# A new table of steps for the odd jobs of a fused attention and mixture-of-experts kernel

## The edit

It changes only constants. The second transposes of x and the first query projection now share step 1; the second query projection moves to step 2 and the second half of the values to step 8. The reciprocals of the denominators go from step 4 to 6, their store from 6 to 7, their load from 10 to 8, the division from 12 to 16. Projection, layer norm, the transposes of its result and the router follow one to three steps later, the rank at step 31 instead of 28. Two units of the row maxima move within their group: from steps 4 and 6 (its last place) to steps 5 and 6 (its middle place).

```diff
--- before.py
+++ after.py
@@ -37,43 +37,43 @@
 LAST_UNIT = [max(u for u, unit in enumerate(SUNITS) if unit[0] == s) for s in range(NT)]
 
 SLOT_X = (0, 1)
-SLOT_Q = (2, 3)
-SLOT_V = (5, 7)
+SLOT_Q = (1, 2)
+SLOT_V = (5, 8)
 SLOT_K = (6, 7)
 SLOT_X_OUT = (0, 1)
-SLOT_ROPE_Q = (2, 3)
+SLOT_ROPE_Q = (1, 2)
 SLOT_ROPE_K = (6, 7)
-SLOT_VALUES = (5, 6)
-SLOT_ROTATE = (3, 7)
+SLOT_VALUES = (5, 7)
+SLOT_ROTATE = (2, 7)
 SLOT_FIRST = (4, 9)
 SLOT_REST = (4, 9)
 SLOT_SECOND = (5, 10)
 SLOT_LAST = (5, 11)
 SLOT_WRITE = (7, 12)
-SLOT_DEN = 2
-SLOT_RECIP = 4
-SLOT_REC_OUT = 6
-SLOT_REC_IN = 10
+SLOT_DEN = 3
+SLOT_RECIP = 6
+SLOT_REC_OUT = 7
+SLOT_REC_IN = 8
 SLOT_NUM = 9
-SLOT_DIVIDE = 12
-SLOT_PROJECT = (15, 16)
-SLOT_ADD = (15, 16)
-SLOT_STATS = (16, 17)
-SLOT_RSQRT = 20
-SLOT_MEAN = 20
-SLOT_NORM = 22
-SLOT_STORE = 21
-SLOT_X1 = (24, 25)
-SLOT_X1_OUT = (24, 25)
-SLOT_SPLIT = 26
-SLOT_LOWER = 29
-SLOT_ROUTER = 26
-SLOT_ROUTER_IN = 26
-SLOT_CHOICE = (26, 27)
-SLOT_MASK = 27
-SLOT_RANK = 28
-SLOT_RANK_IN = 28
-SLOT_EXP = 28
+SLOT_DIVIDE = 16
+SLOT_PROJECT = (18, 19)
+SLOT_ADD = (18, 19)
+SLOT_STATS = (19, 20)
+SLOT_RSQRT = 21
+SLOT_MEAN = 21
+SLOT_NORM = 23
+SLOT_STORE = 22
+SLOT_X1 = (25, 26)
+SLOT_X1_OUT = (25, 26)
+SLOT_SPLIT = 27
+SLOT_LOWER = 30
+SLOT_ROUTER = 27
+SLOT_ROUTER_IN = 27
+SLOT_CHOICE = (27, 28)
+SLOT_MASK = 29
+SLOT_RANK = 31
+SLOT_RANK_IN = 31
+SLOT_EXP = 31
 SLOT_RESIDUAL = 0
 SCATTER_STEPS = 20
 SLOT_WEIGHTS = 31
@@ -84,7 +84,7 @@
 STEPS = 32
 LE = STEPS // NQ
 
-PLACES = [(4, 0), (5, 1), (6, 0), (6, 2), (7, 0), (7, 1), (7, 2), (0, 1), (1, 0), (1, 1), (1, 2)]
+PLACES = [(5, 1), (5, 2), (6, 0), (6, 1), (7, 0), (7, 1), (7, 2), (0, 1), (1, 0), (1, 1), (1, 2)]
 MSLOT = {at: m for m, at in enumerate(PLACES)}
 MHALF = 4
 SPLIT, TURN, TURN_OUT, ROWS_K = (1, 2), (3, 2), 3, 4
```

## The program it belongs to

```python
x = L0_attn_x                                   # (16, 512, 256) f32
q, k, v = heads(wq, bq), heads(wk, bk), heads(wv, bv)   # 16 heads of 16
q, k = rope(q), rope(k)
att = softmax(where(causal, q @ k.T / sqrt(16), -inf))
x = layernorm(x + (att @ v) @ wp.T + bp)
probs = softmax(x @ gate_w.T)                   # 32 experts
top_w, top_idx = top_k(probs, 8); top_w /= sum(top_w)
y = sum over the 8 chosen experts of top_w * ((u * silu(g)) @ down_w.T),  g, u = split(x @ gate_up_w.T)
out = layernorm(x + y)
```

## The kernel as it stood

| | before |
|---|---|
| median of 3 executions | 2586.41 us |
| lowest, highest | 2578.59, 2588.65 us |
| profiled execution, its time | 2585.25 us |
| profiled execution, its span | 2583.4 us |
| TensorE busy (matmul) | 1980.0 us, 77% |
| VectorE busy | 1626.4 us, 63% |
| ScalarE busy | 1335.1 us, 52% |
| GpSimd busy | 1241.9 us, 48% |
| granted TensorE clock, mean | 0.89 |

### Profiler output for the unedited kernel

The page is one execution under the profiler, slowest core; times in us unless marked ns, Lnnn a source line. Parts: engine busy times, 40 slices in busy tenths (PEclk is TensorE's granted clock), DMA queues, the critical chain, the costliest instruction groups (busy, mean ns, idle before and its releaser), DMA issues.

```text
span 2583.4 us, 55889 instructions
## 1 busy us (share of the span) xinstructions
PE 1980.0 (77%) x17104; PEld 1372.9 (53%) x17104; DVE 1626.4 (63%) x3654; ACT 1335.1 (52%) x2865; POOL 1241.9 (48%) x1206
## 2 busy tenths in 40 slices
PE   5888888888888888887777777677677788887750
PEld 3455445554445445444556666556565666666540
DVE  4787777787877778785333334433355566656679
ACT  2665555555454555444545555554555555665540
POOL 1005544445444544554455555555556655565560
PEclk7998999999899999998789888988888898998885
DMA  5557765667666566666554444344566777677777
GB/s 157 160 163 232 227 212 191 212 222 232 197 220 231 192 214 218 214 202 214 189 161 140 143 146 144 124 133 145 193 206 233 243 249 227 214 239 235 260 260 264
DMA packets 290585, 520.31 MB, mean 201 GB/s; under 512 B 46328, under 2 KB 192191, under 8 KB 280528
## 3 DMA queue, kind: packets, MB, share of 16 engines
q1 hardware_dynamic: 206400, 324.46, 41.0%
q0 software_dynamic: 58368, 163.70, 17.1%
q10 hardware_dynamic: 25536, 28.58, 3.3%
HBM read 284.54 MB, written 259.20 MB: 210 GB/s over the span
## 4 chain that ended last, share of the span: by engine, by line
PE 44%; DVE 16%; issue 14%; another core or an unknown queue 9%; ACT 7%; DMA 6%; SPq 3%; ACTq 1%; DVEq 0%; POOL 0%; POOLq 0%
PE ps L1154 4%; DVE mn L1663 4%; PE ps L1135 4%; PE ps L1137 3%; PE ps L1067 3%; PE ps L1081 3%; PE ps L1041 3%; PE ps L1136 3%; PE ps L1016 3%; DMA xTden<-reciprocals 2%; PE ps L1094 2%; PE ps L1202 2%; PE ps L1200 2%; ACT pT L1292 2%
## 5 line engine op out<-in xcount | busy, mean ns | idle before, releaser
L1292 ACT ACTIVATE pT<-ps 128x512 f32<-128x512 f32 (+2 forms) x1008 | 679.0, 702 | 653.8 <-PE ps L1069 269.5
L880 POOL DMA_INDIRECT x_sorted<-xhl,idx x512 | 529.4, 1034 | 549.6 <-DVE xhl L1740 262.4
L1663 DVE TENSOR_REDUCE mn<-ps 128x1 f32<-128x512 f32 (+3 forms) x704 | 416.7, 634 | 98.8 <-PE ps L1043 66.9
L1135 PE MATMUL ps<-pT,gu_hi 128*128 128x256 f16 (+1 forms) x1600 | 412.8, 268 | 58.8 <-issue 42.0
L1137 PE MATMUL ps<-pT,gu_lo 128*128 128x256 f16 (+1 forms) x1600 | 410.0, 267 | 35.6 <-issue 35.3
L1136 PE MATMUL ps<-pT,gu_hi 128*128 128x256 f16 (+1 forms) x1600 | 410.5, 267 | 22.9 <-issue 22.7
L898 POOL DMA_INDIRECT y_tokens<-work,yidx x264 | 277.6, 1052 | 210.2 <-issue 71.7
L1041 PE MATMUL ps<-stacks 96*128 96x512 bf16 (+3 forms) x1024 | 275.4, 311 | 75.3 <-DVE mn L1663 40.7
L1067 PE MATMUL ps<-stacks 99*128 99x512 bf16 (+3 forms) x1024 | 288.3, 312 | 31.2 <-ACT pT L1292 21.8
L1200 PE MATMUL ps<-dn,vx 128*128 x608 | 180.7, 297 | 119.2 <-DVE work L1874 25.1
L1854 DVE SCALAR_TENSOR_TENSOR vx<-vx,ps 128x512 f32<-128x512 f32 x152 | 104.0, 684 | 231.0 <-remote 194.5
(11 more groups left out here) (301 smaller groups left out, 3851.7 us busy)
## 6 DMA issues: line engine op xcount, KB each, us to landing
stacks<-y_tokens SPq DMA_DIRECT2D x64, 1024.0 KB
stacks<-qk_parts SPq DMA_DIRECT2D x128, 384.0 KB
qk_parts<-pbuf SPq DMA_DIRECT2D x62, 384.0 KB
attention<-yev ACTq DMA_DIRECT2D x64, 256.0 KB
qk_parts<-pbuf SPq DMA_DIRECT2D x62, 256.0 KB
stacks<-x_sorted SPq DMA_DIRECT2D x52, 304.0 KB
x_sorted<-pads_h SPq DMA_DIRECT2D x99, 152.0 KB
pbuf<-x_sorted SPq DMA_DIRECT2D x40, 304.0 KB
```

What stands on the lines that cost most here:

```text
L880: pool.indirect_dma_start(xsort[g][:, :], bass.IndirectOffsetOnAxis(ap=at, axis=0), xhl_rows[:, t, :], None).then_inc(s_scat, 16)
L1135: mmul(o, w_hi[k], x_hi[k], start=k == 0, stop=False)
L1292: return nc.scalar.activation(o, i, f, **k)
L1663: V.tensor_reduce(mn[:, tt, h0:h0 + nh], ps[:, odd_bank("max", at, m), 0:nh * n].rearrange("p (a n) -> p a n", a=nh), axis=AX.X, op=ALU.ma ...
```

## Timing with the edit

Change in run time: +2.8%.

The changed kernel takes 2664.51 us (median of ten executions, 2642.59 to 2671.80) against 2586.58 us for the kernel before, measured beside it: a ratio of 1.028, 95% interval 1.0248 to 1.0313. It is slower by 78 us.

What follows compares the result with a forecast made beforehand. The prediction took TensorE to set the attention stage's pace, held up in bursts. 3.0 us won less 1.4 us lost made 1.6 us a batch, 24 us over 15 batches: 2562 us, between 2522 and 2605.

Steps and rivals of the forecast that it cites:

- The wait of the division for the reciprocals: Attention stage: VectorE stands at the division 15.1 us in 8 of about 9 batches; should go, 1.9 us a batch won.
- the query projection's wait for ScalarE's copy: Query projection, now in one step with x's second transposes, waits for ScalarE's 0.60 us copy: estimated 0.8 us a batch lost.
- The forecast net gain of 1.6 us a batch: Attention stage: 3.0 us won less 1.4 us lost a batch, 24 us over 15 batches.
- the old wait: VectorE's wait at the division, with TensorE idle before the projection at the same point; some 3 us a batch counted as won.
- priced at nothing: All moves besides those given a gain or cost: no effect on the time was counted for them.
- 1.4 us in all: Losses a batch: 0.8 us for the query projection's wait, 0.6 us for rank and maxima crowding the last three steps.
- TensorE's idle time in its records: Attention stage: TensorE idle about 15%, some 12 us a batch, and only that can be won.
- the removed waits of the division and projection: 1.9 us of VectorE's wait at the division and about half of TensorE's 2.5 us before the projection, some 3 us a batch.
- The way to the other side: Batch's end and step 1: 1.2 us lost a batch, 2604 us; chance of slower by over 0.5% was 0.22.
- crowding on VectorE at the end of the batch: Part of the slower case: crowding at the batch's end costs two more waits of 1 us.
- a doubled wait at step 1: Part of the slower case: the wait at step 1 doubles; the query projection's wait was estimated at 0.8 us a batch.

## Looking back

### Why the prediction was wrong

**The main cause.** While GpSimd's indirect scatters run (32 a batch), the engines that wait for TensorE learn late that its work is done, and after the change this costs 12.8 us a batch instead of 6.2 us. Over batches 2 to 13 that is 79.8 us more (153.6 less 73.8); the change itself gains 19.8 us there without the scatters, and the two make the 60.0 us that the traces show. With the scatters left out of both kernels the changed one was the faster, 2410.97 against 2432.38 us, and no completion of TensorE came over 0.1 us behind its recorded end. With them, 20.5% of the completions came over 1 us late after the change and 13.3% before it.

**What was right.** The wait of the division for the reciprocals went, as forecast, and the query projection's wait for ScalarE's copy came in at 1.0 us, where 0.8 us was forecast.

**What was right by luck.** The forecast net gain of 1.6 us a batch is what the kernels without scatters show: 70.0 less 68.4 us. But its terms were others. Where the old wait had been (steps 15 to 19) they gain 1.7 us, not the 3.0 us that the forecast counted for it. Steps 2 to 8, whose moves were priced at nothing, gain 4.1 us. Steps 0 and 1 lose 2.4 us, steps 20 to 31 1.4 us and the rest 0.5 us, where 1.4 us in all was allowed.

**The step that failed.** The prediction took what can be won from TensorE's idle time in its records (15% of the stage) and counted the removed waits of the division and projection, 3 us a batch, as won. That sum has no term for completions that reach the waiting engines behind the recorded end; a matmul's recorded end is a model and hid them. In the changed kernel ScalarE got a finished projection 4.2 us behind the recorded end; with the scatters taken away, 0.1 us behind it. With the scatters, the 4.1 us that the change wins at steps 2 to 8 became 0.9 us, and the 1.7 us won at steps 15 to 19, where the wait had been, became 1.4 us lost.

**What pointed to it before.** In the kernel before, batch 1, without scatters, took 69.6 us and batches 2 to 10 took 75 to 79 us with the same attention work, and waits that no recorded end explains stood in its list, 25.9 us for ScalarE's exponentials alone (300 to 1000 us). The prediction names neither.

**The way to the other side.** It was said to be crowding on VectorE at the end of the batch and a doubled wait at step 1, 2604 us. The place was right: the moves at the end of the batch alone gave 1.029 of the time before, and with them put back the kernel took 1.004 of it. The mechanism was not: steps 0, 1 and 20 to 31 lose 3.8 us a batch with scatters or without, 1.6 us of it by the late router and rank, but without scatters the gains are larger than this loss. The query projection's wait at step 1 didn't double.

**What stays open.** Why the same number of scatters costs twice as much after these moves. More completions come late (20.5% against 13.3%, and 14.9% with the end of the batch put back), but why these moves make them so isn't shown. Division and projection put back alone gave 1.020, router and rank put back alone 1.016; neither alone takes the loss away, and moving the scatters to other steps moved the hold-up with them (1.026). That the old wait had covered a part of the hold-up is only argued. How the scatters reach TensorE's signals isn't shown either, nor whether some matmuls ran late too; the rows' bytes aren't it, as with nearly all rows dropped the kernel still took 1.023 of the time before.

### What to carry to other kernels

Compare a stretch in which another engine's work is absent with one in which it runs, before an idle time is counted as winnable: here the one batch without scatters gained 2.8 us, and the later ones lost 5.0 us on average. Where consumers wait for a semaphore although the producer's records end long before, its completions arrive late, and a sum over the producer's busy and idle time misses that. A wait that goes is worth only what the next constraint in that stretch leaves of it.

### What the runs showed of the hardware

TensorE's completions were signalled up to 8.1 us behind their recorded ends while GpSimd issued indirect DMAs of about 1.0 us each, and within 0.1 us of them in the kernels without these DMAs. 32 of them cost 6.2 to 12.8 us a batch, and with nearly all rows dropped no less (batches of 83.0 us). ScalarE's and VectorE's own completions came within 0.1 us of their recorded ends all the time. The Trainium skill (SBUF — State Buffer, section Who interferes with whom) has it that PE and ACT never wait on anyone. That is said of the SBUF's ports; whether these have a part in the late signals, no run here shows.

The granted clock over batches 2 to 13 was 0.94 before and 0.93 after the change, and 0.97 and 0.99 without scatters; TensorE's busy time for the same matmuls was 775.62 and 797.95 us, and 743.39 and 745.90 us without scatters. So a part of what the scatters cost comes as longer matmuls at a lower clock, as at the key projection that took 3.55 us at a granted clock of 0.55 behind such a hold-up and 1.98 us at 1.00.
